# A graph network on one core: edge counts and tile tables of the sort stage, one load of the edge ends, merged compares and split register loads in the adjacency build

## The chip, the cores and the metric

The kernel runs on one core of a Trainium2 chip. The metric is the device time of one execution in microseconds (us); the time before is the median of three runs.

## The reference

Four layers of a graph network over 6,250 nodes with 96 features and 200,000 directed edges (`src`, `dst`, sorted by `dst`). Each layer works on the normalized, rectified features and is added to them:

```python
h = relu(layernorm(x)); x = x + mean_over_edges(h[src] @ W + b, dst)
h = relu(layernorm(x)); x = x + gated(h, edge_attr_32)   # gelu MLP of [h[src], attr], times a sigmoid gate, summed by dst
h = relu(layernorm(x)); x = x + filtered(h, edge_attr_17) # (relu(attr @ W1) @ W2) * h[src], summed by dst
h = relu(layernorm(x)); x = x + gcn(h)                    # 3 rounds of norm * (h @ W)[src], summed by dst
```

## The kernel before

Nodes are padded to 49 blocks of 128 (NB = 49, P = 128), targets also to 25 windows of 256 (NW = 25, WD = 256), and the windows go in pairs, 13 panels of 512 columns (NK = 13). The program is a row of stages; each is one block of code for all engines, which meet at its end. The helpers `chain`, `link` and `step` only add the semaphore waits between DVE's own operations.

*sort* (span 0 to 161 us). SP loads `dst` and `src` as 128 lanes of 1,568 (from L384), DVE finds the 128-node block of each target and whether they ever fall (`bad`, L489). Then 49 passes over all edges (L493 to L501) count, lane by lane, the edges of each target block; PE adds them up (L546 to L548), and DVE turns the counts into tables for the edge passes much later: for each of 1,612 tiles of 128 edges its node block and its first row (`tile_node`, `tile_col`, `tile_row`, L507 to L540), with PE spreading step functions (L552, L557). Beside that ACT's queue loads the node features and all weights (L403 to L432) and waits for them.

*arrange* (161 to 167 us). If the edges are unsorted they are scattered into order; if not, SP writes the pairs (src, dst) in one piece (L607).

*keys* (167 to 884 us). SP loads `src` and `dst` a second time (L969 to L975). DVE packs each edge into one key, from source block, target window and place (L921 to L932), and sorts all keys with a bitonic network: `pair_up` does one step of minima and maxima (L778, L779) over 128 x 2048 keys, `turn_over` has PE transpose them. In between, 8 chunks of one-hot rows (`count_chunk`, L788 to L797: 49 rows by source block, 25 by window) go to PE, which counts the edges of each of 49 x 25 buckets (L1005 to L1014). `place_buckets` (from L799) turns these into places, `describe_tiles` (L854 to L874) into a list of 2,800 parts: groups of up to 128 edges of one bucket, with column and panel of each. At the end each part's edges are gathered, and `lanes` holds for each edge its source (L964) and its target in the window (L965).

*adjacency* (884 to 1775 us). A dense matrix of edge counts is built, source block by source block. For 4 parts at a time DVE compares `lanes` with a constant ramp, 128 wide for the source (L1079) and 256 wide for the target (L1081). PE multiplies the two one-hots of a part into a window of one of 8 PSUM banks (L1100); it loads 16 columns into registers at a time, without range checks. ACT takes the panels in order: for each of 49 blocks it first loads the 13 panel ends, counts of matmuls, into registers (L1113), each with its range checks; then, for each panel, it waits until PE has passed that count, copies the bank out (L1122) and clears the bank of the panel before (L1126), once that one's copy is done. The loop over blocks turns every 8 blocks. DVE loads one value each second group of 4 parts (L1073), the number of banks that must have been cleared, and waits for it. SP sends each panel out (L1155).

After that come the mean layer (to 2250 us), the gated pass over 1,612 tiles (to 5440), the filter pass (to 8250) and the three rounds of the last layer. They use the tile tables and the matrix.

## Time and profile before

| | us |
|---|---|
| median of 3 runs (lowest, highest) | 9491.43 (9485.81, 9510.82) |
| profiled execution, its own time | 9460.62 |
| its span | 9458.9 |

The profile shows one execution on the core. Times are microseconds from the start of the span. PE is TensorE, DVE VectorE, ACT ScalarE, POOL GpSimd, SP SyncE; a name with q is the engine's queue of DMA issues. A row of a timeline gives start, duration, engine, line, operation, destination and sources, and in brackets the idle time ahead of it with what ended that. A row with `x4` joins neighbouring instructions. Durations of pipelined instructions overlap, so the price of one in a series is best read from start to start.

### The profile page before, as it was taken

The numbers are of one execution on the slowest core, as the hardware profiler recorded it, in microseconds if no ns is written. First come the engines' busy times: TensorE is split into PE (matmuls) and PEld (weight loads), VectorE is DVE, ScalarE is ACT, GpSimd is POOL, SyncE is SP. The second block draws the span as 40 slices with busy tenths as digits, with TensorE's granted clock in tenths as the row PEclk, the third lists the DMA queues.
The fourth block names the chain that finished last, engine by engine and source line by source line (L and its number), as shares of the span: only waits on it lengthen the run. The fifth ranks groups of instructions, "written<-read, shape, count | busy, mean of one in ns | idle before, by whom it ended". The sixth has DMA issues, their size and how long they took to land. (4 is left out here: it accounts for less than half of the span.)

```text
span 9458.9 us, 138015 instructions
## 1 busy us (share of the span) xinstructions
PE 6316.6 (67%) x29807; PEld 4290.1 (45%) x29809; DVE 4479.5 (47%) x15862; ACT 1735.8 (18%) x3492; POOL 3236.7 (34%) x3353
## 2 busy tenths in 40 slices
PE   1513777695555555555545558888877888779999
PEld 0511333473333333333333335555555555568777
DVE  6887777614555555555555443333333333342222
ACT  0012777301111111111111111111111111100000
POOL 0003000003444444444444435555555555500000
PEclk9955777797666666666666665665666565679999
DMA  1050322362222222222222311111211111236666
GB/s 35 1 185 32 104 90 90 120 263 72 59 59 59 59 59 59 59 59 59 59 59 59 49 29 34 35 35 35 36 34 35 33 35 34 33 105 258 245 241 234
DMA packets 1052869, 766.23 MB, mean 81 GB/s; under 512 B 869013, under 2 KB 978277, under 8 KB 1033206
## 3 DMA queue, kind: packets, MB, share of 16 engines
q1 hardware_dynamic: 897158, 511.15, 18.7%
q0 software_dynamic: 131808, 243.11, 10.2%
q10 hardware_dynamic: 23776, 10.58, 0.4%
q8 instruction: 43, 0.70, 0.0%
q14 instruction: 84, 0.69, 0.0%
HBM read 659.37 MB, written 143.22 MB: 85 GB/s over the span
## 5 line engine op out<-in xcount | busy, mean ns | idle before, releaser
L1752 POOL DMA_INDIRECT rows<-node_rows_wide,idx_ring x1612 | 1535.2, 952 | 1634.2 <-DMA idx_ring<-sorted_pairs 1160.6
L1752 POOL DMA_INDIRECT rows<-node_rows,idx_ring x1612 | 1530.0, 949 | 1201.2 <-DMA idx_ring<-src_all 704.1
L1801 PE MATMUL ps_sum<-hots,act_ring 128*97 128x128 f32 x3224 | 747.9, 405 | 1496.1 <-DVE hots L1786 1199.5
L1801 PEld LDWEIGHTS ps_sum<-hots,act_ring 128*97 128x97 f32 x3224 | 617.4, 257 | 1879.5 <-DVE accT L1795 1413.3
L1789 DVE TENSOR_SCALAR hots<-iota,lane_all 128x128 f32<-128x128 f32 x1612 | 462.4, 288 | 1803.7 <-remote 1271.7
L1828 PE MATMUL ps_e<-w1e,aT 128*128 128x384 f32 x1612 | 1004.3, 771 | 25.5 <-DVE aT L1863 23.3
L1801 PE MATMUL ps_sum<-hots,msg 128*96 128x128 f32 x3224 | 726.6, 400 | 425.6 <-DVE hots L1789 185.9
L1328 PE MATMUL ps_conv<-conv_rows,adj_ring 128*128 128x288 bf16 x7497 | 940.3, 288 | 47.9 <-DMA adj_ring<-adjacency 25.3
L1795 DVE TENSOR_TENSOR accT<-accT,ps_sum 97x128 f32 (+1 forms) x3224 | 911.0, 283 | 9.6 <-PE ps_sum L1801 4.0
L1328 PEld LDWEIGHTS ps_conv<-conv_rows,adj_ring 128*128 128x128 f16 x7497 | 737.4, 98 | 235.6 <-issue 26.0
L1801 PEld LDWEIGHTS ps_sum<-hots,msg 128*96 128x96 f32 x3224 | 627.0, 259 | 456.7 <-DVE accT L1795 324.9
L1100 PE MATMUL ps_blocks<-dst_hot,src_hot 128*128 128x256 bf16 x2800 | 679.8, 408 | 198.9 <-DVE dst_hot L1081 194.3
L1908 PEld LDWEIGHTS ps_w<-w2w,hid 97*128 97x128 f32 x3224 | 577.3, 269 | 508.2 <-issue 479.0
L1863 DVE STREAM_TRANSPOSE aT<-attr_ring 128x128 f32<-128x128 f32 x403 | 125.7, 312 | 1335.0 <-DMA attr_ring<-sorted_attr 948.0
L1901 PE MATMUL ps_e<-aT,w 18*96 18x512 f32 x806 | 659.6, 910 | 42.1 <-ACT aT L1817 30.8
L1908 PE MATMUL ps_w<-w2w,hid 97*128 97x96 f32 x3224 | 661.1, 370 | 13.1 <-issue 7.5
L1817 ACT ACTIVATE aT<-ps_t 18x512 f32<-18x512 f32 x403 | 235.6, 585 | 2031.8 <-remote 1676.9
L1828 PEld LDWEIGHTS ps_e<-w1e,aT 128*128 128x128 f32 x1612 | 464.4, 317 | 259.7 <-issue 244.5
L1100 PEld LDWEIGHTS ps_blocks<-dst_hot,src_hot 128*128 128x128 bf16 x2800 | 334.1, 119 | 544.7 <-issue 348.3
L1786 DVE TENSOR_SCALAR hots<-iota,lane_all,gate 128x128 f32<-128x128 f32 x1612 | 567.5, 355 | 14.6
L1847 ACT ACTIVATE th<-z,half_gb 128x4 f32<-128x4 f32 x403 | 119.9, 297 | 2372.3 <-DVE z L1880 1245.5
L1081 DVE TENSOR_TENSOR dst_hot<-iota_h,lanes 128x1024 bf16<-128x1024 bf16 x700 | 483.9, 691 | 0.0
(324 smaller groups left out, 6785.8 us busy)
## 6 DMA issues: line engine op xcount, KB each, us to landing
adj_ring<-adjacency SPq DMA_DIRECT2D x144, 2176.0 KB, 7.7
adjacency<-panels SPq DMA_DIRECT2D x588, 128.0 KB, 1.7
idx_ring<-sorted_pairs SPq DMA_DIRECT2D x1612, 1.0 KB
attr_ring<-sorted_attr SPq DMA_DIRECT2D x1612, 16.0 KB
rows<-node_rows_wide,idx_ring POOLq DMA_INDIRECT x1612
attr_ring<-sorted_attr SPq DMA_DIRECT2D x1612, 8.5 KB
rows<-node_rows,idx_ring POOLq DMA_INDIRECT x1612
sorted_attr<-in_edge_attr SPq DMA_DIRECT2D x5, 5000.0 KB
```

The source lines that it names most:

```text
L1081: v.tensor_tensor(dst_hot[:, r, n, :, :], iota_h[:, :, :], lane[1].to_broadcast([P, WD, HK]), ALU.is_equal).then_inc(ends_hot.sem, 1)
L1100: pe.matmul(ps_b[:, dyn(at[j], WD)], src_hot[:, r, j // HK, :, j % HK], dst_hot[:, r, j // HK, :, j % HK], start=False, stop=True, skip_gr ...
L1328: last = pe.matmul(ps[:, d, 0:width], ring[:, c, s * cols + d * P:s * cols + (d + 1) * P], nodes[:, c * CB + s, 0:width], start=(c == 0 an ...
L1752: g.indirect_dma_start(out=rows[:, r, j, 0:width], out_offset=None, in_=table, in_offset=bass.IndirectOffsetOnAxis(ap=idx, axis=0)).then_i ...
L1786: last = v.tensor_scalar(hots[:, r % 2, j, :], iota[:, :], lane, gate[:, r % 3, j:j + 1], ALU.is_equal, ALU.mult)
L1789: last = v.tensor_scalar(hots[:, r % 2, j, :], iota[:, :], lane, None, ALU.is_equal)
L1795: v.tensor_tensor(acc, acc, ps_sum[0:M, ra % 2, j, :], ALU.add).then_inc(added.sem, 1)
L1801: last = pe.matmul(ps_sum[0:M, r % 2, j, :], what(r, j), hots[:, r % 2, j, :], start=True, stop=True)
L1817: a.activation(aT[:, r % 2, :], ps_t[0:kk, r % 2, :], ACT.Copy).then_inc(attrT_kept.sem, 1)
L1828: last = pe.matmul(ps_e[:, r % 2, c, 0:4 * D], aT[:, r % 2, :], w1e[:, 2 * c:2 * c + 2, :].rearrange("p j d -> p (j d)"), start=True, stop ...
L1901: pe.matmul(ps_e[0:D, r % 2, :], w17[:, :], aT[:, r % 2, :], start=True, stop=True).then_inc(edge_mm.sem, 1)
L1908: last = pe.matmul(ps_w[:, r % 2, j, 0:D], hid[:, r % 2, j * P:(j + 1) * P], w2w[:, :], start=True, stop=True)
```

## The change

Six edits go together.

1. The 49 counting passes and PE's sums of them move into the branch of *arrange* that runs for unsorted edges. In *sort* only the verdict on the order is left, with one small matmul. PE's two matmuls over the counts (cleared to zero in *sort*) run in *arrange* in either case.
2. The tile tables come from the bucket counts. The one-hot rows get one more, the upper or lower half of the target window; two small matmuls turn the counts by window into counts by half window, that is by 128-node block. `list_tiles`, two `take_nodes` and two `take_rows` hold DVE's old table operations, each put behind every second step of the first merge that spans all lanes; PE's matmuls for them run between. POOL makes the number tables in *keys*.
3. The ends stay where *sort* loaded them (in memory used later by `accT`), so the second load goes.
4. The list of parts is made on 97 partitions, so that column and panel lie in different ones, with one copy more.
5. `lanes` gets a third row, the target less 128, and the two compares of a group become one over 3 x 128 columns.
6. ACT loads the 13 panel ends as 4, 4 and 5, ahead of panels 0, 4 and 8.

```diff
+ENDS = 1 + WD // P
...
+PANEL_GROUPS = {0: 4, 4: 4, 8: NK - 8}
...
+        lower = sbuf("accT", [P, NP], F32, mid)
+        accT = lower[0:D + 1, :]
+        ends_k = lower[:, NP - 2 * COLS:NP].bitcast(I32).rearrange("p (a b) -> p a b", a=2)
...
-                    chain(v, vec, v.tensor_copy(pairs[:, :, 0], src_i[:, :]))
+                    chain(v, vec, v.tensor_scalar(pairs[:, :, 0], src_i[:, :], N - 1, None, ALU.min))
...
-                    n0 = vec.n
-                    with v.Fori(0, GS) as i:
-                        for k in range(GB):
-                            b = i * GB + k
-                            if k in (0, 3, 6):
-                                v.wait_ge(vec.sem, b + n0)
-                            v.tensor_scalar(mask_h[:, k % 3, :], blk_h[:, :], iota[:, dyn(b, 1)], None, ALU.is_equal,
-                                            ALU.add, accum_out=count[:, dyn(b, 1)]).then_inc(vec.sem, 1)
...
-                    chain(v, counted, v.tensor_copy(bad[:, :], bad[:, :]))
...
+                    v.tensor_copy(bad[:, :], bad[:, :]).then_inc(judged.sem, 1)
+                    v.wait_ge(judged.sem, 2)
                     chain(v, vec, v.tensor_scalar(disorder[:, :], ps[0:1, 6, 0:1], 1.0, None, ALU.min))
-                    chain(v, vec, v.tensor_copy(total[:, :], ps[:, 1, 0:NB]))
-                    chain(v, vec, v.tensor_scalar(tiles_f[:, :], total[:, :], float(P - 1), None, ALU.add))
-                    chain(v, vec, v.tensor_copy(tiles_i[:, :], tiles_f[:, :]))
-                    chain(v, vec, v.tensor_scalar(tiles_i[:, :], tiles_i[:, :], 7, None, ALU.logical_shift_right))
-                    chain(v, vec, v.tensor_copy(tiles_f[:, :], tiles_i[:, :]))
...
-                    chain(v, vec, v.tensor_scalar(tile_no[:, :], tile_no[:, :], start_col[:, 0:1], None,
-                                                  ALU.is_ge))
-                    v.tensor_copy(diag[:, :], diag[:, :]).then_inc(steps_up.sem, 1)
-                    v.wait_ge(columns.sem, 1)
-                    for c in range(4):
-                        cs = slice(c * PC, (c + 1) * PC)
-                        chain(v, vec, v.tensor_scalar(tile_node[:, cs], ps[:, 2 + c, 0:PC], -float(P), None, ALU.add))
-                    chain(v, columns, v.tensor_copy(tile_col[:, :], tile_node[0:1, :]))
...
-                    chain(v, vec, v.tensor_scalar(tile_row[:, :], row_f[:, :], float(PADDED), None, ALU.min))
...
-                    for c in range(4):
-                        last = pe.matmul(ps[:, 2 + c, 0:PC], block_w[:, :], tile_no[:, c * PC:(c + 1) * PC],
-                                         start=True, stop=True)
...
+                    pe.wait_ge(judged.sem, 1)
+                    pe.matmul(ps[0:1, 6, 0:1], bad[:, :], ones_p[:, 0:1], start=True, stop=True).then_inc(judged.sem, 1)
...
+                        with v.Fori(0, GS) as i:
...
+                                v.tensor_scalar(mask_h[:, k % 3, :], blk_h[:, :], iota[:, dyn(b, 1)], None, ALU.is_equal,
+                                                ALU.add, accum_out=count[:, dyn(b, 1)]).then_inc(vec.sem, 1)
...
+                        v.tensor_copy(count[:, :], count[:, :]).then_inc(counted.sem, 1)
+                        v.wait_ge(offsets.sem, 1)
+                        chain(v, vec, v.tensor_copy(total[:, :], ps[:, 1, 0:NB]))
...
                     with v.Else():
                         v.sem_inc(vec.sem, vec.n - n_if)
+                        v.sem_inc(counted.sem, 1)
+
+                @block.tensor
+                def _(pe):
+                    pe.wait_ge(counted.sem, 1)
+                    pe.matmul(ps[:, 0, 0:NB], before[:, :], count[:, :], start=True, stop=True)
+                    pe.matmul(ps[:, 1, 0:NB], ones_p[:, :], count[:, :], start=True,
+                              stop=True).then_inc(offsets.sem, 1)
 
...
+                    g.iota(tile_no, [[1, T]], base=0, channel_multiplier=0,
...
+                    g.memset(block_w[0:NB, :], float(P)).then_inc(made.sem, 1)
+                    g.iota(of_window[0:NB + 1, :], [[0, P]], base=0, channel_multiplier=1,
+                           allow_small_or_imprecise_dtypes=True).then_inc(made.sem, 1)
...
+                    v.tensor_copy(onehots[:, NB, :], dst_half[:, cols])
...
+                    v.wait_ge(made.sem, m0 + ADJ_MADE)
+                    v.sem_inc(passed_v.sem, 1)
                     v.wait_ge(onehot_used.sem, OCN)
+                    step(v, v.tensor_scalar(of_upper[0:NB + 1, :], of_window[0:NB + 1, :], float(NB), None, ALU.is_equal))
+                    link(v, v.tensor_copy(counts[0:NB + 1, 0:NW], ps_c[0:NB + 1, 0:NW]))
+                    link(v, v.tensor_scalar(of_lower[0:NB + 1, :], of_upper[0:NB + 1, :], -2.0, 1.0, ALU.mult, ALU.add))
+                    v.sem_inc(tables_go.sem, 1)
...
+                def list_tiles(v):
+
+                    v.wait_ge(tables_in.sem, 1)
...
+                    link(v, v.tensor_copy(halves[:, :, 1], upper))
+                    link(v, v.tensor_scalar(tiles_f, total, float(P - 1), None, ALU.add))
+                    link(v, v.tensor_copy(tiles_i, tiles_f))
...
+                    link(v, v.tensor_scalar(tile_no, tile_no, start_col, None, ALU.is_ge))
+                    v.sem_inc(tables_go.sem, 1)
...
+                def take_nodes(v, half):
+
+                    v.wait_ge(tables_in.sem, 2 + half)
+                    for c in range(2):
+                        cs = slice((2 * half + c) * PC, (2 * half + c + 1) * PC)
+                        step(v, v.tensor_scalar(tile_node[:, cs], ps_n[:, c, 0:PC], -float(P), None, ALU.add))
+                    settle(v)
+                    if half:
+                        link(v, v.tensor_copy(tile_col[:, :], tile_node[0:1, :]))
+                    v.sem_inc(tables_go.sem, 1)
...
+                def take_rows(v, half):
+
+                    v.wait_ge(tables_in.sem, 4 + half)
+                    for c in range(2):
+                        cs = slice((2 * half + c) * PC, (2 * half + c + 1) * PC)
+                        step(v, v.tensor_tensor(row_f[:, cs], row_f[:, cs], ps_n[0:1, c, 0:PC], ALU.subtract))
+                    settle(v)
+                    if half:
+                        link(v, v.tensor_scalar(tile_row[:, :], row_f, float(PADDED), None, ALU.min))
+                    else:
+                        v.sem_inc(tables_go.sem, 1)
+
+                table_steps = [lambda v: take_rows(v, 1), lambda v: take_rows(v, 0), lambda v: take_nodes(v, 1),
+                               lambda v: take_nodes(v, 0), list_tiles, lambda v: None]
...
-                    to, count = part_to[:, 0, :], part_to[:, 1, :]
-                    packed = work[0:1, 0:T2]
-                    link(v, v.tensor_tensor_scan(packed, keep[0:1], table[0:1, :, 2], 0.0, ALU.mult, ALU.add))
-                    link(v, v.tensor_copy(to, packed))
-                    link(v, v.tensor_scalar(count, to, 12, None, ALU.logical_shift_right))
-                    step(v, v.tensor_scalar(to, to, 4095, None, ALU.bitwise_and))
+                    packed = work[0:97, 0:T2]
+                    link(v, v.tensor_tensor_scan(packed, keep[0:97], table[0:97, :, 2], 0.0, ALU.mult, ALU.add))
+                    step(v, v.tensor_copy(part_col, packed[0:1]))
+                    link(v, v.tensor_copy(part_panel, packed[96:97]))
+                    step(v, v.tensor_scalar(part_panel, part_panel, 12, None, ALU.logical_shift_right))
+                    step(v, v.tensor_scalar(part_col, part_col, 4095, None, ALU.bitwise_and))
...
-                    chain(v, vec, v.memset(src_k[96:P, LAST:COLS], 2 * NP))
-                    chain(v, vec, v.memset(dst_k[96:P, LAST:COLS], 0))
-                    v.wait_ge(made.sem, m0 + ADJ_MADE)
+                    v.wait_ge(made.sem, m0 + 1)
...
-                    v.wait_ge(sort_in.sem, 96)
...
+                    link(v, v.tensor_scalar(piece, dst_k, LOG_P, 1, ALU.logical_shift_right, ALU.bitwise_and))
+                    step(v, v.tensor_copy(dst_half, piece))
+                    settle(v)
...
                         for j in reversed(range(LOG_SN)):
                             cur = pair_up(v, cur, 0, 1 << j, False)
+                            if not flip and j % 2 == 0:
+                                table_steps[j // 2](v)
...
-                    link(v, v.tensor_copy(lanes[:, 1, :], part_keys))
+                    step(v, v.tensor_copy(lanes[:, 1, :], part_keys))
+                    link(v, v.tensor_scalar(lanes[:, 2, :], part_keys, float(P), None, ALU.subtract))
...
-                    sp.wait_ge(vec.sem, v0 + 2)
-                    for t, a in ((src_k, src_in), (dst_k, dst_in)):
-                        lanes = a[0:(P - 1) * COLS].rearrange("(p j) -> p j", j=COLS)
-                        last = a[(P - 1) * COLS:E].rearrange("(p j) -> p j", p=1)
-                        sp.dma_start(t[0:96, :], lanes[0:96, :]).then_inc(sort_in.sem, 16)
-                        sp.dma_start(t[96:P - 1, :], lanes[96:P - 1, :]).then_inc(sort_in.sem, 16)
-                        sp.dma_start(t[P - 1:P, 0:LAST], last).then_inc(sort_in.sem, 16)
...
                         count(c)
+                    pe.wait_ge(tables_go.sem, 1)
+                    pe.matmul(ps_p[:, P:P + NW], of_lower[0:NB + 1, :], counts[0:NB + 1, 0:NW], start=True, stop=True)
+                    pe.matmul(ps_p[:, 2 * P:2 * P + NW], of_upper[0:NB + 1, :], counts[0:NB + 1, 0:NW], start=True,
+                              stop=True).then_inc(tables_in.sem, 1)
...
+                    for n in range(4):
+                        pe.wait_ge(tables_go.sem, n + 2)
+                        of = block_w[0:NB, :] if n < 2 else gap_col
+                        for c in range(2):
+                            last = pe.matmul(ps_n[0:P if n < 2 else 1, c, 0:PC], of,
+                                             tile_no[:, (n % 2 * 2 + c) * PC:(n % 2 * 2 + c + 1) * PC], start=True, stop=True)
+                        last.then_inc(tables_in.sem, 1)
...
-                            lane = [lanes[:, k, dyn(q * GK + n * HK, HK)].unsqueeze(1) for k in range(2)]
-                            v.tensor_tensor(src_hot[:, r, n, :, :], iota_h[:, 0:P, :],
-                                            lane[0].to_broadcast([P, P, HK]), ALU.is_equal)
-                            v.tensor_tensor(dst_hot[:, r, n, :, :], iota_h[:, :, :],
-                                            lane[1].to_broadcast([P, WD, HK]), ALU.is_equal).then_inc(ends_hot.sem, 1)
+                            lane = lanes[:, :, dyn(q * GK + n * HK, HK)].unsqueeze(2)
+                            v.tensor_tensor(end_hot[:, r, n, :, :, :],
+                                            iota_h[:, :, :].unsqueeze(1).to_broadcast([P, ENDS, P, HK]),
+                                            lane.to_broadcast([P, ENDS, P, HK]), ALU.is_equal).then_inc(ends_hot.sem, 1)
...
-                        ends = nc.values_load_multi_w_load_instructions(
-                            panel_end[0:1, dyn(i * NK, NK)], [ACTE], min_val=1, max_val=T2)[1]
                         for k in range(NK):
+                            if k in PANEL_GROUPS:
+                                ends = nc.values_load_multi_w_load_instructions(
+                                    panel_end[0:1, dyn(i * NK + k, PANEL_GROUPS[k])], [ACTE], min_val=1, max_val=T2)[1]
+                                ends = dict(zip(range(k, NK), ends))
```

## Rows read from the trace of the kernel before

**Rows 1.** The page, its first line.

```profile
span 9458.9 us, 138015 instructions
```

**Rows 2.** Windows by stage: length, busy by engine, clock, DMA share, GB/s.

```profile
0.00:161.00 161.00, 12.61 (x22) 4.42 (x23) 113.72 (x153) 0.04 (x2) 5.81 (x14) 1.00 0.13 31
161.00:884.00 723.00, 210.04 (x1824) 201.17 (x1824) 561.39 (x1154) 43.45 (x63) 57.30 (x57) 0.74 0.21 69
884.00:1775.00 891.00, 682.74 (x2807) 335.10 (x2808) 686.81 (x1408) 628.92 (x1275) 76.12 (x42) 0.72 0.27 92
```

**Rows 3.** Groups by line, 0 to 200 us.

```profile
L498 DVE TENSOR_SCALAR_CACHE_REDUCE mask_h<-blk_h,iota 128x1568 bf16<-128x1568 bf16 x49 | 88.2, 1844 | 4.0 <-DVE mask_h L498 3.5 <-DVE bad L489 0.4
```

**Rows 4.** Timeline of the sort stage.

```profile
39.82 1.79 DVE L489 TENSOR_REDUCE bad<-mask 128x1 f32<-128x1568 f32 x1
...
135.93 0.21 DVE L507 COPY total<-ps_sort 128x49 f32<-128x49 f32 x1
...
147.08 2.42 DVE L534 TENSOR_SCALAR tile_node<-ps_sort 128x403 f32<-128x403 f32 x4 [5.83 <-PE ps_sort L552]
...
161.09 0.34 SPq L607 DMA_DIRECT2D sorted_pairs<-pairs  x1
```

**Rows 5.** Timeline, ACT's DMA queue in the sort stage.

```profile
46.90 0.44 ACTq L431 DMA_DIRECT2D w1e<-in_L_gnn_gW  x1
```

**Rows 6.** Windows, sort stage: length, busy by engine, clock, DMA share, GB/s.

```profile
50.00:52.00 2.00, 0.00 (x0) 0.00 (x0) 2.00 (x3) 0.00 (x0) 0.00 (x0) 1.00 0.00 0
```

**Rows 7.** Timeline of the keys stage, its start.

```profile
167.05 0.14 POOL L724 IOTA lane_no<- 128x1 int32 x1 [160.36 <-POOLq L568]
...
171.38 0.46 DVE L919 MEMSET keys<- 128x480 f32 x1 [0.17 <-DVE sign L918]
190.19 0.98 DVE L922 TENSOR_SCALAR keys<-ends_k 128x1568 int32<-128x1568 int32 x1 [18.35 <-DMA ends_k<-in_dst]
...
194.11 1.79 DVE L926 TENSOR_TENSOR keys<-keys 128x1568 int32<-128x1568 int32 x1
...
203.51 5.97 DVE L794 TENSOR_SCALAR shared<-src_b 128x196 bf16<-128x196 bf16 x49
```

**Rows 8.** Timeline of the keys stage, DVE, later.

```profile
451.03 1.23 DVE L778 TENSOR_TENSOR keys<-keys 128x1024 f32<-128x1024 f32 x1
...
535.95 1.60 DVE L868 CAST accT<-ends_k 1x2800 int32<-1x2800 f32 x1
...
881.64 1.75 DVE L965 CAST lanes<-keys 128x3072 bf16<-128x3072 int32 x1
```

**Rows 9.** Groups by line, the adjacency build.

```profile
L1079 DVE TENSOR_TENSOR src_hot<-iota_h,lanes 128x512 bf16<-128x512 bf16 x700 | 297.8, 425 | 201.4 <-ACT ps_blocks L1126 175.9 <-PE ps_blocks L1100 22.0 <-remote 0.7
```

**Rows 10.** Timeline of ACT, end of block 26 to start of 28.

```profile
1370.02 0.68 ACT L1122 ACTIVATE panels<-ps_blocks 128x512 f16<-128x512 f32 x1
...
1371.02 0.36 ACT L1122 ACTIVATE panels<-ps_blocks 128x128 f16<-128x128 f32 x1
1371.18 0.70 ACT L1126 ACTIVATE ps_blocks<-zeros 128x512 f32<-128x512 f32 x1
1376.99 0.60 ACT L1122 ACTIVATE panels<-ps_blocks 128x512 f16<-128x512 f32 x1 [5.12 <-PE ps_blocks L1100]
...
1389.12 0.69 ACT L1126 ACTIVATE ps_blocks<-zeros 128x512 f32<-128x512 f32 x1
1392.98 0.60 ACT L1122 ACTIVATE panels<-ps_blocks 128x512 f16<-128x512 f32 x1 [3.17 <-PE ps_blocks L1100]
```

**Rows 11.** Timeline of DVE and of PE in the build.

```profile
1226.14 0.42 DVE L1079 TENSOR_TENSOR src_hot<-iota_h,lanes 128x512 bf16<-128x512 bf16 x1
1226.47 0.69 DVE L1081 TENSOR_TENSOR dst_hot<-iota_h,lanes 128x1024 bf16<-128x1024 bf16 x1
1227.08 0.42 DVE L1079 TENSOR_TENSOR src_hot<-iota_h,lanes 128x512 bf16<-128x512 bf16 x1
...
1227.49 7.79 PE L1100 MATMUL ps_blocks<-dst_hot,src_hot 128*128 128x256 bf16 x32 [0.90 <-DVE dst_hot L1081]
```

More of the change, by code:

```diff
@@ L233, in graph_kernel @@
         act = sem("act")
+        judged = sem("judged")
         counted = sem("counted")
+        tables_go = sem("tables_go")
+        tables_in = sem("tables_in")
         offsets = sem("offsets")
-        steps_up = sem("steps_up")
-        columns = sem("columns")
         tails = sem("tails")
@@ L374, in graph_kernel @@
             assert (PADDED - E) % ZR == 0 and (PADDED - E) // ZR <= P
-            PC = T // 4
-            assert T % 4 == 0 and PC <= 512
             ps_ctx = sort_ctx.enter_context(nc.psum_tensor("ps_sort", [P, 8, 512], F32))
@@ L473, in _ @@
                     chain(v, vec, v.memset(ones_c[:, :], 1.0))
+                    chain(v, vec, v.memset(count[:, :], 0.0))
                     chain(v, vec, v.memset(st_a[:, :, :, :], 0.0))
@@ L509, in _ @@
-                    chain(v, vec, v.tensor_copy(tiles_i[:, :], tiles_f[:, :]))
-                    chain(v, vec, v.tensor_scalar(tiles_i[:, :], tiles_i[:, :], 7, None, ALU.logical_shift_right))
-                    chain(v, vec, v.tensor_copy(tiles_f[:, :], tiles_i[:, :]))
-                    for end, size, start in ((t_end, tiles_f, t_start), (e_end, total, e_start)):
-                        chain(v, vec, v.tensor_tensor_scan(end[:, :], ones_c[:, 0:NB], size[:, :], 0.0,
-                                                           ALU.mult, ALU.add))
-                        chain(v, vec, v.tensor_tensor(start[:, :], end[:, :], size[:, :], ALU.subtract))
@@ L544, in _ @@
                     pe.wait_ge(made.sem, MADE)
-                    pe.wait_ge(counted.sem, 1)
-                    pe.matmul(ps[:, 0, 0:NB], before[:, :], count[:, :], start=True, stop=True)
-                    pe.matmul(ps[0:1, 6, 0:1], bad[:, :], ones_p[:, 0:1], start=True, stop=True)
-                    pe.matmul(ps[:, 1, 0:NB], ones_p[:, :], count[:, :], start=True,
-                              stop=True).then_inc(offsets.sem, 1)
-                    pe.wait_ge(steps_up.sem, 1)
-                    for c in range(4):
-                        last = pe.matmul(ps[:, 2 + c, 0:PC], block_w[:, :], tile_no[:, c * PC:(c + 1) * PC],
-                                         start=True, stop=True)
-                    last.then_inc(columns.sem, 1)
-                    pe.wait_ge(columns.sem, 2)
-                    for c in range(4):
-                        last = pe.matmul(ps[0:1, 2 + c, 0:PC], gap_col[:, :], tile_no[:, c * PC:(c + 1) * PC],
-                                         start=True, stop=True)
-                    last.then_inc(columns.sem, 1)
+                    pe.wait_ge(judged.sem, 1)
+                    pe.matmul(ps[0:1, 6, 0:1], bad[:, :], ones_p[:, 0:1], start=True, stop=True).then_inc(judged.sem, 1)
             def is_unsorted(eng):
@@ L676, in stmp @@
                     return sbuf(name, shape, dt, ctx)
-                ends_k = stmp("ends_k", [P, 2, COLS], I32)
                 src_k, dst_k = ends_k[:, 0, :], ends_k[:, 1, :]
                 work = ends_k[:, :, :].rearrange("p a b -> p (a b)").bitcast(F32)
-                src_b = stmp("src_b", [P, COLS], BF16)
-                dst_w = stmp("dst_w", [P, COLS], BF16)
+                lane_space = lanes[:, :, :].rearrange("p c t -> p (c t)")
+                src_b, dst_w, dst_half = (lane_space[:, k * COLS:(k + 1) * COLS] for k in range(3))
+                numbers = lane_space[:, 3 * COLS:3 * TP].bitcast(F32)
+                tile_no = numbers[0:NB, 0:T]
+                block_w, of_window, of_upper, of_lower = (numbers[:, T + k * P:T + (k + 1) * P] for k in range(4))
+                assert T + 4 * P <= 3 * (TP - COLS) // 2
+                row_f = tile_row[:, :].bitcast(F32)
+                PC = T // 4
+                assert T % 4 == 0 and PC <= 512
+                by_block = [spare[:, k * (NB + 1):(k + 1) * (NB + 1)] for k in range(10)]
+                total, tiles_f, tiles, t_end, t_start, e_end, e_start, ones_b, counts, stairs = by_block
+                tiles_i = tiles.bitcast(I32)
+                squares = [spare[0:NB, (10 + k) * (NB + 1):(10 + k) * (NB + 1) + NB] for k in range(4)]
+                gap, gap_step, diag, diag2 = squares
+                start_col, gap_col = stairs[0:NB, 0:1], stairs[0:NB, 1:2]
                 both_keys = stmp("keys", [P, 2 * SN])
```

107 lines of the change are left out of this document (53 added, 54 removed).

## The prediction

> **What bounds the kernel now.** The page gives the span; the profiled execution took 9460.62 us, 1.7 us more than its span [rows 1] and 0.3% under the median of 9491.43 us. 0.3% is also about what a measurement of this kernel can tell from no change. I make the sum against the profiled execution and take it off the median. The windows by stage come next [rows 2]: the change touches the first 161 us, the keys up to 884 us and the build of the adjacency up to 1775 us. The passes behind it keep every instruction, so 7,684 of the 9,459 us can't move. In the first window DVE is busy 113.72 of 161 us, in the second 561.39 of 723: DVE's own list of work sets the end there, and what leaves or joins DVE counts nearly in full. In the third no engine is full: DVE 686.81, PE 682.74 and ACT 628.92 of 891 us. There one must ask who waits for whom.
>
> **The build's pace is ACT's.** The groups by line show DVE held up 201.4 us, 175.9 of them by ACT's clears [rows 9]. What holds ACT itself is in its timeline [rows 10], which names PE as releaser; the regular spacing speaks otherwise. A block of 128 source nodes takes 13 copies and 13 clears. From the first copy (1376.99) to the last clear (1389.12) is 12.13 us, and the clear takes half a microsecond more (a copy and a clear go from 1370.02 to 1371.02), so 12.65 us of work. Then ACT stands still: 5.12 us ahead of 1376.99, 3.17 ahead of 1392.98. The starts of all 49 blocks repeat two values, about 17.95 and 16.0 us apart (12 blocks have the short gap; five, at the turns of the loop, have some 3 us more). Edges fall unevenly into the blocks; a wait for PE would scatter. What is the same in each block is the load of its 13 panel ends into registers, which must be done ahead of the first copy. I read the gap as that load.
>
> **Edge counts by lane, and the tables, leave the first stage.** The 49 passes take 88.2 us of DVE [rows 3], and the tables follow. The stage ends when SP's write of the pairs starts at 161.09 [rows 4], 1.5 us after DVE's last operation. With the counts gone DVE has its verdict on the order soon after the sum that starts at 39.82 and takes 1.79. Late next are ACT's loads of weights: the last is issued at 46.90 [rows 5], DMA moves nothing after 50 us [rows 6], and I put its last byte at about 48.8, so the write starts at about 50.3. Gain 110.8. The two matmuls of the counts now stand in the next stage, where PE waits for nothing but a count of a semaphore; the pairs take from 161.09 to 167.05 there, which covers them. SP, ACT and POOL are moved past nothing else.
>
> **Second load of the ends.** Keys begin at 167.05 [rows 7]; the first operation on the ends starts at 190.19, after 18.35 us of waiting for DMA. Without the load there remain the small operations up to the fill at 171.38 (0.46): from 170.05, that is 1.8 us, and 0.4 around them. 23.1 becomes 2.2: gain 20.9. SP's six issues go too; its clearing of the bucket starts moves up and nobody waits for it.
>
> **What the keys stage gets on DVE.** The half bit of the target: two passes at 0.98 as at 190.19, 2.0. One more copy in each of 8 counting chunks at 0.12 (49 in 5.97), 1.0. The number tables that POOL now makes in this stage run beside the 13 us of key building, in which DVE needs only the lane number; 1.0 in case. Three small operations in placing the buckets at 0.2, as at 135.93, 0.7. The new waits: DVE waits there for POOL's tables, finished some 200 us before, and PE for the copied counts, with the sums that the placing needs queued behind; that is in the 0.7. The tables themselves: the small operations from 135.93 until PE starts, 5.83 ahead of 147.08, are 5.3; four reads of PSUM 2.42, four subtractions the same, and two passes over 1612 columns at 1.0 [rows 4]: 12.1. PE's part is costed at nothing: before, DVE waited 5.83 and about as much again for 8 matmuls each; now four at a time run under two merge steps, each a minimum of 1.23 us and a maximum of the same [rows 8]. Without that cover it would be 11.5. The longer description of parts adds a copy on one partition, 1.6, the third lane row a pass over 3072 columns, 1.75 [rows 8]. Together 20.2. Outside the build: −110.8 − 20.9 + 20.2 = **−111.5**.
>
> **The merged compares.** 512 and 1024 elements now start 0.33 and 0.61 us after one another, 0.94 in all [rows 11]. If the price is a fixed part and one per element, 1536 take 0.33 + 2 × 0.28 = 0.89; the fixed part saved is 0.05 of 0.94. DVE saves some 35 us that it then waits for ACT: nothing on the path. The cover is ACT's pace: 14.3 groups a block come to 13.4 us, ACT's block to 17.9.
>
> **The load in three pieces.** The trace has no row for a register load; I bound it. A clear can be handed over once the copy before it is done, so the load can start about when copy 12 of the block is done, 1370.70 [rows 10], and it ends by 1376.99: 6.3 us for 13 values (4.3 in the short blocks). Let *a* be what one load costs apart from its values. Three loads cost 6.3 + 2*a*. Each can hide under what is already handed over: 1.05 us at the block's start (1370.70 to the end of the last clear), about 1.35 in the middle (a clear, a copy and a clear, less the part gone). Visible are then 6.3 + 2*a* − 3.75 against 5.3 now (the gap from 1371.70): gain 2.75 − 2*a* a block. With *a* = 0, 49 blocks give 135 us. The other end comes from DVE, which loads one value every second group, every 1.88 us, and shows no gap [rows 11]: with a value at 0.4 (5 us over 13) and the issue of four compares in the same time, *a* is below about 1.3, which gives 0.15 a block, −7. No row is nearer to one end; I take the middle, *a* = 0.65: 1.45 a block, **−71**. ACT's block is then 16.5, above PE's: 32 matmuls in 7.79 [rows 11], 57 a block, 13.9. So ACT still sets the pace.
>
> A rule speaks against the split: the Trainium skill, page "DMA: Bandwidth & Descriptors", section "Latency and other measured facts", gives a load into registers a floor of about 0.6 us, to be shared by loading several at once. By it two more loads would cost an estimated 1.2 us a block, 59 in all, if nothing hid them; the sum would be −111.5 + 59. My sum goes by the rows instead.
>
> **Sum:** −111.5 − 71 = −182.5; 9491.4 − 182.5 = **9309 us**.
>
> **Rivals.** (a) *The split hides nothing.* If ACT doesn't run ahead within a block, only the first load hides its 1.05 us, as now, and the gap grows by 2*a*: with the same 0.65, 1.3 a block, 64 us. For it: each copy also waits for PE, and such a wait may hold what is behind it. Against it: the last clear starts 0.16 us after the last copy (1371.02, 1371.18), so it had been handed over. With *a* from 0 to 1.3 it gives 9380 to 9507, in the middle 9444. Chance 0.12. (b) *The loads hide altogether* and PE becomes the bound: 49 × (17.9 − 13.9) = 196, 9184. For it: the clears that come earlier also free DVE. Against it: three loads can't come below 2.5 us visible by the sum above. Chance 0.06. (c) *Slower:* the merged compare, one operand of which is now spread over four dimensions, falls to the rate of the full-width operation at 194.11, 1568 elements in 1.79 [rows 7]. 1536 would take 1.75, a group 0.94 → 1.75; 700 groups 1225 us against the build's 891: +334 − 111.5, 9714. It decides from 1.15 us a group (16.5 over 14.3), and makes up for the gains from 1.43. Against it: the two compares of now have the same runs of four values and the same broadcast and go at 0.6 ns an element. Chance 0.03. (d) *The counts still run*, if the edges are taken as unsorted: SP's write of the pairs in one piece [rows 4] is the sorted branch. Without the first gain the time is 9491.4 − 20.9 + 20.2 − 71 = 9420. Chance 0.01.
>
> **Numbers.** Forecast 0.78. Its own range: *a* from 0 to 1.3 gives 9245 to 9373, with some 10 us either way for the median. The range goes from 9238 into the fast end of (a), to 9395; (b), the rest of (a), (c) and (d) stay out, 0.2. Faster by over 0.3% (below 9463): all but (c) and the third of (a) with *a* above 0.85, 0.93; within 0.3%: that third, 0.04; slower: (c), 0.03.
>
> **What would show it.** Right: no pass over the 49 blocks; the pairs written at 50 us; the first key operation 2 us after the stage begins; the tables' operations in the first full merge without waits for PE; in the build merged compares of 0.9 us, and in each ACT block three short gaps that sum to 2.5 to 4.5. Wrong: one gap a block as long as before, or gaps of equal length at all three places that sum to over 5.3 (a); PE without idle time (b); compares above 1.15 us with DVE without idle time (c).

## The result and the profile after

The changed kernel takes 9290.25 us (median of 8 runs, 9268.96 to 9332.51), the kernel before 9481.13 us (8 runs, 9471.77 to 9510.82): a ratio of 0.9796, 95% interval 0.9775 to 0.9816. That is 191 us, against 182.5 forecast. The profiled execution took 9310.88 us, span 9309.1.

The windows of the three stages that the change touches, cut where the stages now begin and end (length, busy PE, PEld, DVE, ACT, POOL, granted clock, DMA share, GB/s):

```profile
0.00:50.50 50.50, 0.19 (x2) 0.12 (x3) 14.18 (x27) 0.04 (x2) 2.82 (x11) 1.00 0.40 99
56.90:774.05 717.15, 223.98 (x1844) 206.32 (x1844) 579.60 (x1196) 43.31 (x63) 65.33 (x61) 0.74 0.19 65
774.05:1566.30 792.25, 676.65 (x2807) 332.60 (x2808) 631.40 (x701) 636.29 (x1273) 79.69 (x40) 0.80 0.31 104
```

Against [rows 2] the first stage is 50.5 us long in place of 161, the keys stage is as long as it was, and the build is 792 us in place of 883. DVE's busy time in the first stage went from 113.72 to 14.18.

The end of the first stage, in the timeline:

```profile
40.33 1.79 DVE L473 TENSOR_REDUCE bad<-mask 128x1 f32<-128x1568 f32 x1
...
42.67 0.15 DVE L478 TENSOR_SCALAR disorder<-ps_sort 1x1 int32<-1x1 f32 x1 [0.37 <-PE ps_sort L484]
...
47.33 0.44 ACTq L420 DMA_DIRECT2D w1e<-in_L_gnn_gW  x1
50.51 0.34 SPq L532 DMA_DIRECT2D sorted_pairs<-pairs  x1
...
50.88 0.66 PE L587 MATMUL ps_sort<-count,before 128*128 128x49 f32 x2 [8.24 <-DVEq L582]
...
51.34 0.63 PE L588 MATMUL ps_sort<-count,ones_p 128*128 128x49 f32 x2
```

The sum that judges the order ends at 42.12, the verdict is there at 42.67, and no pass over the 49 blocks follows it. The pairs are written at 50.51 in place of 161.09 [rows 4], behind ACT's last load of weights, issued at 47.33. PE's two sums of the counts run beside that write.

The start of the keys stage:

```profile
56.93 0.13 POOL L689 IOTA lane_no<- 128x1 int32 x1 [53.23 <-POOLq L493]
...
58.54 1.25 POOL L697 TENSOR_SCALAR_AFFINE_SELECT src_all<-src_all 49x49 f32<-49x49 f32 x1
58.80 0.91 DVE L951 TENSOR_SCALAR keys<-accT 128x1568 int32<-128x1568 int32 x1
59.75 2.31 DVE L952 CAST lanes<-keys 128x1568 bf16<-128x1568 int32 x1
59.76 1.47 POOL L699 IOTA lanes<- 49x1612 f32 x1
61.20 2.24 POOL L701 IOTA tile_row<- 1x1612 f32 x1
61.98 2.29 DVE L953 TENSOR_SCALAR keys<-keys 128x1568 int32<-128x1568 int32 x1
...
64.30 0.98 DVE L954 TENSOR_SCALAR keys<-accT 128x1568 int32<-128x1568 int32 x1
```

The first operation on the ends starts 1.87 us after the stage, where it was 23.14 [rows 7]. But the two operations behind it take 2.31 and 2.29 us instead of the 0.98 that the same forms take at 64.30. POOL's number tables run in those microseconds.

The table operations inside the first full merge, DVE's timeline:

```profile
333.18 1.22 DVE L751 TENSOR_TENSOR keys<-keys 128x1024 f32<-128x1024 f32 x1
334.36 0.10 DVE L839 MEMSET h<- 128x50 f32 x1
...
338.09 1.05 DVE L857 TENSOR_SCALAR lanes<-lanes,h 49x1612 f32<-49x1612 f32 x1
339.29 1.22 DVE L750 TENSOR_TENSOR keys<-keys 128x1024 f32<-128x1024 f32 x1
```

From 334.36 to 339.29 they stand between two merge steps without a wait. The groups by line show the same for the other four pieces: L865 2.1 us, L868 0.99, L876 2.1, L879 0.99, none with idle time ahead of it.

In the build, the limits by which its length is read here (first and last row that frame it), and ACT's timeline from the end of one block over the next:

```profile
774.05 0.27 DVE L1108 MEMSET no_lanes<- 128x256 uint32 x1 [0.63 <-PEq L624]
...
1566.33 5.32 POOL L1291 MEMSET mean_hT<- 1x6272 f32 x1 [710.63 <-SPq L1273]
```

```profile
1213.26 0.63 ACT L1168 ACTIVATE ps_blocks<-zeros 128x512 f32<-128x512 f32 x1
1214.94 0.60 ACT L1164 ACTIVATE panels<-ps_blocks 128x512 f16<-128x512 f32 x1 [1.05 <-PE ps_blocks L1140]
...
1218.42 0.62 ACT L1168 ACTIVATE ps_blocks<-zeros 128x512 f32<-128x512 f32 x1
1219.70 0.60 ACT L1164 ACTIVATE panels<-ps_blocks 128x512 f16<-128x512 f32 x1 [0.66 <-PE ps_blocks L1140]
...
1223.18 0.62 ACT L1168 ACTIVATE ps_blocks<-zeros 128x512 f32<-128x512 f32 x1
1225.05 0.60 ACT L1164 ACTIVATE panels<-ps_blocks 128x512 f16<-128x512 f32 x1 [1.26 <-PE ps_blocks L1140]
...
1229.21 0.62 ACT L1168 ACTIVATE ps_blocks<-zeros 128x512 f32<-128x512 f32 x1
1230.29 0.60 ACT L1164 ACTIVATE panels<-ps_blocks 128x512 f16<-128x512 f32 x1 [0.45 <-PE ps_blocks L1140]
```

These rows answer to [rows 10]. The one gap of 5.12 us has become three: 1.05 at the start of the block (1214.94), 0.66 ahead of the fifth panel, 1.26 ahead of the ninth, 2.97 together. The block that starts at 1214.94 is the one of 1376.99 in [rows 10]: 15.35 us to the next start in place of 15.99, with the short gap behind it in both. Blocks with the long gap behind them took 17.95 or some 18.2. Of those away from the turns of the loop most take between 15.93 and 16.84 now (the block before, from 1198.70, takes 16.24), and the five whose own ends are aligned, so that their gaps are short, 14.6 to 14.9.

What fills these gaps has rows of its own. Beside the copies and clears the profile lists, as `ACTq`, the instructions of ACT's sequencer, those on registers among them. By source line it gives their count, their shortest, median and longest duration in ns, and the first and last start. For the load of the panel ends ahead of 1376.99, in the kernel before:

```profile
L1113 ACTq FUSED_REGOPS  x14: 69/147/147, 1370.7 to 1376.6; - x14
L1113 ACTq SEQ_ASSERT  x13: 18/18/18, 1374.1 to 1376.8; - x13
L1113 ACTq TENSOR_LOAD <-accT x1: 3050/3050/3050, 1370.8 to 1370.8; - x1
...
L1073 DVEq TENSOR_LOAD <-accT x350: 299/306/1001, 884.0 to 1759.5; - x175
```

The load of 13 values takes 3.05 us, and 13 pairs of check instructions follow, one every 0.22 us, up to 1376.8; the copy starts at 1376.99. The load runs from 1370.8 beside the copy of 1371.02 and the clear of 1371.18 [rows 10], which had been handed over. The last line has DVE's loads of one value in the same kernel: 0.306 us in the median. In the changed kernel the three loads of the block from 1214.94 take 0.99, 1.00 and 1.38 us:

```profile
L1155 ACTq TENSOR_LOAD <-accT x1: 988/988/988, 1212.9 to 1212.9; - x1
L1155 ACTq TENSOR_LOAD <-accT x1: 1003/1003/1003, 1217.7 to 1217.7; - x1
L1155 ACTq TENSOR_LOAD <-accT x1: 1377/1377/1377, 1222.4 to 1222.4; - x1
```

The groups by line:

```profile
L1140 PE MATMUL ps_blocks<-end_hot 128*128 128x256 bf16 x2800 | 673.7, 409 | 114.6 <-DVE end_hot L1120 107.5 <-issue 6.0
L1120 DVE TENSOR_TENSOR end_hot<-iota_h,lanes 128x1536 bf16<-128x1536 bf16 x700 | 631.1, 963 | 158.0 <-ACT ps_blocks L1168 85.6 <-PE ps_blocks L1140 70.3 <-remote 0.7
```

DVE's idle time ahead of its compares is 158.0 us, with PE's buffers now named for 70.3 of it; before, it was 201.4 with 22.0 for PE [rows 9]. ACT still leads, but PE and DVE are close behind.

Where the 191 us are: the start of the pairs' write moved by 110.6 us, the stage of that write is 0.46 longer (from its start to POOL's first instruction in keys), keys 0.15 longer, the build (1566.33 − 774.05 = 792.28 against 882.63) 90.35 shorter. That is 200.3 us. In the profiled executions the passes behind the build are 50.6 us longer than before. Those passes kept their instructions. The two profiled executions together lie 41 us off their medians, the one after 20.6 above and the one before 20.5 below. If that distance lies in the passes, which no run shows, 9 are left, within the interval of the ratio, 0.2% to either side.

### The profile page after: what moved, and what is told of

The parts are those of the page before. It is cut to its first block and busy times, and to the rows that moved or that the text cites. A ratio compares the mean times of both kernels' runs of the same rounds, so it can differ in the third digit from the quotient of the medians.

```text
span 9309.1 us, 136660 instructions
## 1 busy us (share of the span) xinstructions
PE 6259.9 (67%) x29811; PEld 4261.5 (46%) x29813; DVE 4348.0 (47%) x15078; ACT 1741.4 (19%) x3492; POOL 3241.0 (35%) x3354
## 5 line engine op out<-in xcount | busy, mean ns | idle before, releaser
L1870 PE MATMUL ps_e<-w1e,aT 128*128 128x384 f32 x1612 | 984.0, 757 | 24.8 <-issue 24.8
L1140 PE MATMUL ps_blocks<-end_hot 128*128 128x256 bf16 x2800 | 673.7, 409 | 114.6 <-DVE end_hot L1120 107.5
L1120 DVE TENSOR_TENSOR end_hot<-iota_h,lanes 128x1536 bf16<-128x1536 bf16 x700 | 631.1, 963 | 158.0 <-ACT ps_blocks L1168 85.6
L1140 PEld LDWEIGHTS ps_blocks<-end_hot 128*128 128x128 bf16 x2800 | 331.6, 118 | 456.9 <-issue 238.0
```

Source lines behind the costliest of these rows:

```text
L1120: v.tensor_tensor(end_hot[:, r, n, :, :, :], iota_h[:, :, :].unsqueeze(1).to_broadcast([P, ENDS, P, HK]), lane.to_broadcast([P, ENDS, P, H ...
L1140: pe.matmul(ps_b[:, dyn(at[j], WD)], src_hot[:, r, j // HK, :, j % HK], dst_hot[:, r, j // HK, :, j % HK], start=False, stop=True, skip_gr ...
L1870: last = pe.matmul(ps_e[:, r % 2, c, 0:4 * D], aT[:, r % 2, :], w1e[:, 2 * c:2 * c + 2, :].rearrange("p j d -> p (j d)"), start=True, stop ...
```

## The experiments

Each starts from the changed kernel. "Build" is read in each trace as above, from the clearing of `no_lanes` to the first operation of the next stage. Each is read in one trace. Traces whose build code is the same differ by 0.6 to 1.7 us: 791.61 in e8 against 792.28 in the changed kernel, 718.26 in e9 against 719.93 in e5, 720.49 in e10 against 719.85 in e7.

| run | edit | build, us | gap ahead of most blocks |
|---|---|---|---|
| before | | 882.63 | 5.12 |
| changed | | 792.28 | 1.05 and two inside |
| e1 | one load of 13 ends | 881.99 | 5.12 |
| e2 | e1, rows of 16 words | 808.44 | 3.09 |
| e3 | e1, no range checks | 755.84 | 2.33 |
| e4 | two compares | 796.82 | 1.05 and two inside |
| e5 | 13 loads of one | 719.93 | none that repeats |
| e6 | 4, 4 and 5, rows of 16 words | 738.76 | 0.38 |
| e7 | e1 with e2 and e3 | 719.85 | none that repeats |

**e1, the split undone.**

```diff
-PANEL_GROUPS = {0: 4, 4: 4, 8: NK - 8}
+PANEL_GROUPS = {0: NK}
```

> The changed kernel with one edit undone: ACT loads all 13 panel ends of a block at once again. Theory (the split load makes the whole gain of the build): the build, from the clearing of no_lanes to the first operation of the next stage, goes from 792 us back to 880 to 885, one gap a block of 5.1 us (3.2 in every fourth) and no gap inside; the time is 0.9 to 1.0% above the changed kernel's. Rival (the merged compare has a part in it, since PE waited for DVE): the build comes to 855 to 875.

The build is 881.99 us, 0.6 less than before, and ACT's timeline has the old gaps:

```profile
1194.79 0.60 ACT L1164 ACTIVATE panels<-ps_blocks 128x512 f16<-128x512 f32 x1 [5.14 <-PE ps_blocks L1140]
...
1210.79 0.60 ACT L1164 ACTIVATE panels<-ps_blocks 128x512 f16<-128x512 f32 x1 [3.17 <-PE ps_blocks L1140]
```

The time is 0.989 of the kernel before (0.9843 to 0.9937), 0.96% above the changed kernel's 0.9796. So the split makes the gain of the build, and with one load the merged compare does nothing for the time.

**e2, the ends of a block at multiples of 64 bytes.** Before, block i's 13 words begin at 52 x i bytes.

```diff
-panel_end[0:1, dyn(i * NK + k, PANEL_GROUPS[k])]
+panel_end[0:1, dyn(i * 16 + k, PANEL_GROUPS[k])]
```

> As e1, and the 13 ends of a block lie in rows of 16 words, so that each block's ends begin at a multiple of 64 bytes. Theory (the short gap of every fourth block comes from where its 13 words of 4 bytes begin: 52 bytes a block, a multiple of 16 in every fourth): all 49 gaps are 3.2 us, the build 36 x 1.95 = 70 us shorter than in e1, 810 to 815. Rival (it comes from the place in the loop over 8 blocks): no gap changes, 880 to 885.

Away from the turns of the loop every block now has a gap of 3.1 to 3.4 us, with the same 13 ends in one load, and that load takes 1.09 us in place of 3.05 (its sequencer row is the last line):

```profile
1209.10 0.60 ACT L1165 ACTIVATE panels<-ps_blocks 128x512 f16<-128x512 f32 x1 [3.11 <-PE ps_blocks L1141]
...
1225.00 0.60 ACT L1165 ACTIVATE panels<-ps_blocks 128x512 f16<-128x512 f32 x1 [3.09 <-PE ps_blocks L1141]
...
1240.90 0.60 ACT L1165 ACTIVATE panels<-ps_blocks 128x512 f16<-128x512 f32 x1 [3.09 <-PE ps_blocks L1141]
...
L1156 ACTq TENSOR_LOAD <-accT x49: 1017/1093/3200, 774.6 to 1561.8; - x49
```

The build falls by 73.6 us to 808.44, near the 810 to 815 of the theory; the place within the loop's eight blocks does not make the short gap. That the gap is the load, and not a wait for PE, is shown by this: PE's work is the same, only addresses moved, and the load's own row shrank by as much as the gap, 2.0 us.

**e3, no range checks.** The values are raised to 0 one by one, at the waits.

```diff
-    [ACTE], min_val=1, max_val=T2)[1]
+    [ACTE], min_val=1, max_val=T2, skip_runtime_bounds_check_because=...)[1]
...
-a.wait_ge(block_mm.sem, ends[k])
+a.reg_alu(at_least, ends[k], 0, ALU.max)
+a.wait_ge(block_mm.sem, a.snap(at_least))
```

> As e1, but the 13 ends are loaded without range checks (two sequencer instructions a value), and each is raised to at least 0 by one register operation at the wait that uses it. Theory (the price of the load is half words, half checks: 0.22 us a word of reading not aligned, the rest the checks): the gap falls by 1.5 to 3 us, to 2 to 3.6, the build to 780 to 830. Rival 1 (the price is the reading of the words): the gap stays above 4.3, build above 850. Rival 2 (it is the checks alone): the gap falls below 1.5 and PE or DVE sets the pace, build below 770.

```profile
1181.20 0.60 ACT L1167 ACTIVATE panels<-ps_blocks 128x512 f16<-128x512 f32 x1 [2.33 <-PE ps_blocks L1140]
...
1196.35 0.60 ACT L1167 ACTIVATE panels<-ps_blocks 128x512 f16<-128x512 f32 x1 [2.33 <-PE ps_blocks L1140]
...
1209.93 0.60 ACT L1167 ACTIVATE panels<-ps_blocks 128x512 f16<-128x512 f32 x1 [0.76 <-PE ps_blocks L1140]
...
L1156 ACTq TENSOR_LOAD <-accT x49: 1086/3049/7449, 773.6 to 1510.9; - x49
```

The gap falls from 5.12 to 2.33: 26 check instructions of the sequencer less ahead of the first copy (and one more that raises a value), 2.8 us. The load itself keeps its 3.05 us. The build, 755.84, is below the expected 780 to 830: the blocks with the aligned ends come to uneven gaps between 0.36 and 1.26, so there the load is no longer all that sets the pace. Words and checks both cost, as the theory had it: 3.05 us for reading 13 values, 1.09 where the first is aligned, and some 2.8 for their checks.

**e4, the merged compare undone.**

```diff
-v.tensor_tensor(end_hot[:, r, n, :, :, :], ...)
+v.tensor_tensor(src_hot[:, r, n, :, :], iota_h[:, 0:P, :], lane[0]..., ALU.is_equal)
+v.tensor_tensor(dst_hot[:, r, n, :, :], iota_h[:, :, :], lane[1]..., ALU.is_equal)
```

> The changed kernel with the merged compare undone: two compares a group, 512 and 1024 wide, pitch 0.94 us in place of 0.875; the third lane row is still made. Theory (ACT sets the pace): the build stays within 5 us of 792. Rival (with ACT's block at 16 us, DVE's 13.4 us a block and its exchange with PE over two buffers share in the pace): the build is 15 to 45 us longer.

The build is 796.82, 4.5 us longer, which is more than traces of one code differ by: the theory, at its edge. The time is 0.9802 of the kernel before (0.9763 to 0.9841), not to be told from the changed kernel's. With the split, two compares give 882.63 − 796.82 = 85.8 us, and the merge the last 4.5.

**e5, thirteen loads of one value**, to measure what a load costs apart from its values.

```diff
-PANEL_GROUPS = {0: 4, 4: 4, 8: NK - 8}
+PANEL_GROUPS = {k: 1 for k in range(NK)}
```

> The changed kernel with the 13 panel ends loaded one by one, each ahead of its panel, range checks kept. Measures the fixed price a of a load. With a = 0.3 us (from the gain of 2.1 us a block measured against the 2.75 - 2a of the prediction) a single load costs some 0.8 us, less than the 1.0 us of copy and clear that it can hide under: no gap at a block's start above 0.6, and PE and DVE set the pace, build 700 to 745 us. Rival (a load has a floor of 0.6 us and the value comes on top, over 1.05 together): every panel waits, build above 760 us.

The build takes 719.93 us, in the theory's range. Away from the turns of the loop blocks start 14.3 us apart in the mean, from 13.1 to 16.0; no gap repeats (those at a block's start lie unevenly between 0 and 1.4, above the 0.6 of the theory), and PE and DVE are close to full, with 646 and 602 of some 693 us (groups by line, from 800 us on; the last line is the sequencer's):

```profile
L1140 PE MATMUL ps_blocks<-end_hot 128*128 128x256 bf16 x2708 | 646.1, 409 | 47.3 <-DVE end_hot L1120 37.0 <-issue 8.7
L1120 DVE TENSOR_TENSOR end_hot<-iota_h,lanes 128x1536 bf16<-128x1536 bf16 x675 | 601.8, 959 | 89.0 <-ACT ps_blocks L1168 57.8 <-PE ps_blocks L1140 30.7
...
L1155 ACTq TENSOR_LOAD <-accT x637: 271/285/903, 773.2 to 1486.7; - x160
```

Thirteen loads with their checks hide under 13 copies and clears. A load of one value takes 0.285 us in the median, and its two check instructions follow.

**e6, the split load with rows of 16 words** (the edit of e2).

> The changed kernel (loads of 4, 4 and 5) with the ends of a block in rows of 16 words. Theory: every block looks like the fourth ones of the changed kernel, gap at the start 0.45, inside 0.6, but PE and DVE then hold the pace more often: 15.0 to 15.5 us a block, build 745 to 770. Rival (the pace of 15.4 in the fourth blocks is already that of PE and DVE, and the others would have to wait as well): build 775 to 792.

738.76, less than either expected range. The gap at the start of a block is 0.38 in most blocks, the one ahead of the ninth panel 0.53 (0.8 in every eighth block), and the one ahead of the fifth lies unevenly between 0 and 0.8. I had taken the 15.4 of the fourth blocks for nearer to PE's pace than it is.

**e7, one load, rows of 16 words, no checks** (e2 and e3 together).

> One load of 13 ends a block, rows of 16 words, no range checks, raised to 0 at the wait. Theory (words and checks add up): the gap of 2.3 us in e3 loses the 1.95 of the unaligned reading and PE sets the pace at 13.9 us a block or somewhat less, build 690 to 725 against 756 in e3. Rival (DVE's and PE's exchange over two buffers holds the pace near that of the fourth blocks of e3 with what follows them, 14.5): build 725 to 750.

719.85: the same as e5 within what traces of one code differ by, through another way of getting ACT's loads out of the path. Away from the turns of the loop the starts are 14.2 us apart in the mean; the prediction had 13.9 for PE's own work.

**e8, two orders of the first stages.** ACT's wait for its loads of weights goes one stage on; POOL's tables wait for the first chunk of one-hots.

```diff
-                    a.wait_ge(stored.sem, 16 * len(loads))
...
+                    g.wait_ge(onehot_ready.sem, 1)
                     g.iota(tile_no, [[1, T]], base=0, channel_multiplier=0,
```

> The changed kernel with two orders changed: ACT waits for its loads of weights in the stage that writes the pairs, not at the end of the sort stage, and POOL makes the number tables of the tile lists only after the first chunk of one-hots, not beside the key building. Theory: the pairs' write starts at 44 to 46 us instead of 50.5 (DVE's verdict at 42.8 and the end of the stage 1.5 us on), and the two key operations that took 2.3 us beside POOL's iota take 0.98, keys stage 2.5 us shorter. Rival: the end of the sort stage waits for something else, SP's stores or POOL, and stays above 48; or DVE's two long operations are slow for another reason and stay at 2.3.

```profile
42.46 0.15 DVE L477 TENSOR_SCALAR disorder<-ps_sort 1x1 int32<-1x1 f32 x1 [0.37 <-PE ps_sort L483]
...
47.26 0.44 ACTq L420 DMA_DIRECT2D w1e<-in_L_gnn_gW  x1
49.13 0.34 SPq L531 DMA_DIRECT2D sorted_pairs<-pairs  x1
...
58.22 0.98 DVE L956 CAST lanes<-keys 128x1568 bf16<-128x1568 int32 x1
59.11 0.97 DVE L957 TENSOR_SCALAR keys<-keys 128x1568 int32<-128x1568 int32 x1
```

Half of the theory falls. The pairs' write moves by 1.4 us only, to 49.13, though DVE's verdict is there at 42.6. What it stands behind is ACT's issuing itself: the last of its loads is issued at 47.26. The other half holds: the two operations take 0.98 and 0.97, and the keys stage is 2.2 us shorter (714.9 against 717.1).

**e9 and e10, what the experiments point to.** e9 takes the single loads of e5, the orders of e8, and lets SP issue the loads of weights from the 21st on. e10 is the same with the load of e7.

```diff
-                    for dst, src in loads:
+                    for dst, src in loads[:20]:
...
+                    for dst, src in loads[20:]:
+                        sp.dma_start(dst, src).then_inc(stored.sem, 16)
```

> The changed kernel with the loads one by one (e5), the two orders of e8, and the second half of the weight loads (16 or so of 42 stay on neither: from the 21st on) issued by SP, idle from 12.5 us on, so that ACT is done issuing before DVE's verdict. Theory: in e8 the end of the sort stage waited for ACT's issuing (last issue at 47.3, stage end 1.5 on); with it shared the pairs are written at 44 to 45 us; build 720, keys stage 715; together 78 to 82 us below the changed kernel, ratio to the kernel before 0.970 to 0.973. Rival (the end of the sort stage is SP's or DMA's): the pairs stay at 48 to 49.

> As e9, but with one load of 13 ends a block in rows of 16 words, without range checks, raised to 0 at the wait (e7). Theory: with the loads hidden either way PE and DVE set the pace, so build 720 and the same time as e9 within 0.3%. Rival (the checks on ACT cost where they are hidden too): 5 to 15 us less than e9.

```profile
42.82 0.15 DVE L480 TENSOR_SCALAR disorder<-ps_sort 1x1 int32<-1x1 f32 x1 [0.37 <-PE ps_sort L486]
...
44.48 0.37 SPq L534 DMA_DIRECT2D sorted_pairs<-pairs  x1
```

Now the pairs are written at 44.48 (e9, whose rows these are), 1.5 us after the verdict, so ACT's issuing was what the stage ended on. The build of e9 is 718.26 us, its keys stage 714.9. e9 takes 0.972 of the kernel before on its chip (0.9694 to 0.9746; medians 9093.17 and 9346.06), as expected, e10 0.9736 (0.971 to 0.9761), the same within 0.3%. Both beat the changed kernel's 0.9796.

## Why the prediction was right, and where a step was off

The predicted 9309 us lie 19 above the measured 9290, and the terms show where. That the sum came so close owes something to luck: its second largest term stood in the middle of a wide range, and the stages of the two traces gained 200.3 us against 182.5 forecast.

- *Counts and tables out of the first stage.* Forecast −110.8, measured −110.6. What is late next was named rightly, ACT's loads, but the reason only in part: I put the end at the last byte's landing. e8 and e9 show that the landing is worth 1.4 us and the issuing the 4.6 behind it.
- *Second load.* −20.9 forecast, −21.3 measured.
- *What keys gets.* The stage was to be 0.7 us shorter and is 0.15 longer. The table operations are 11.1 us (4.9 + 2.1 + 1.0 + 2.1 + 1.0) against 12.1, and PE's part is hidden as costed. The step that failed is "1.0 in case" for POOL's tables beside the key building: they cost 2.64, in two operations of DVE at 2.3 us in place of 0.98, and e8 gets most of it back.
- *Merged compares.* The pitch of a group without waits is 0.87 to 0.88 against the 0.89 worked out. "Nothing on the path" holds for one load (e1: 0.6 us) and is off by 4.5 us with three (e4): the cover that the prediction named, ACT's pace, had become thin.
- *The load in three pieces.* This is the term that was mis-sized: −71 forecast, −85.8 without the merged compare and −90.35 with it. The mechanism is the one named, by e1 (the split makes the gain), by e2 and e3 (the gap is made of reading words and of checking them) and by the sequencer's rows. Wrong is the sentence that the trace has no row for a register load: it has one for each, 3.05 us for ACT's 13 values and 0.306 for DVE's one, and the second puts *a* at about 0.3 or less, where the sum allowed 1.3, if a load costs ACT what it costs DVE. The load was rightly read to start when copy 12 is done (1370.8 against 1370.70). The short gap stands ahead of 11 blocks, not 12. Of the form 2.75 − 2*a* the blocks at ACT's pace show 17.95 − 15.95 = 2.0, so *a* comes to about 0.38 rather than the 0.65 taken as the middle. By the rows the two further loads cost 0.99 + 1.00 + 1.38 − 3.05 = 0.32 us together, some 0.5 with the register instruction ahead of each (from 1217.6 to 1217.7), so an estimate of *a* from them is 0.25. The difference from 0.38 would lie in how much was hidden, which the sum also assumed; no run separates the two. Not 49 x 2.0 = 98 but 90 came of it, unevenly: past the first blocks, those with the short gap behind them became 0.35 or 0.65 us shorter, those that begin with aligned ends some 3.3, those at the loop's turns 3.2 to 3.9.
- *The floor of a load into registers.* The Trainium skill, page "DMA: Bandwidth & Descriptors", section "Latency and other measured facts", gives such a load a floor of some 0.6 us, to be spread by unrolling. This trace differs, and it decides: in e5 the loads of one value take 0.285 us in the median and 0.271 at the least. The 59 us that the floor would have cost here didn't appear, and thirteen loads of one value were faster than one of thirteen (719.93 against 881.99), because each ran under work already handed over.
- *Rivals.* (a) is out: the split hides most. (b) is not what this change did, but e5 and e7 reach it, and it is worth 163 us against the kernel before, not 196: the turns of the loop and the exchange of PE and DVE stay. (c) is out by the pitch of 0.87 to 0.88, (d) by the missing passes.

## What to carry to other kernels

An idle time of constant length that a profile puts down to another engine may be the engine's own sequencer, as it was here. Read the sequencer's rows of the source line, its register loads and range checks, which give the price directly; spread them over work that is already handed over, and test it by moving addresses or leaving out checks rather than by adding up busy time. When a stage loses its longest list, see also what the queue of a side engine has still to issue, not only what has to land.

## What the runs showed that I had not expected

- *Where the words begin.* Thirteen words loaded into ACT's registers cost about 2.0 us less when they begin at a multiple of 16 bytes from the row's start (a load of 1.09 us in place of 3.05; gaps of 3.17 and 5.12 in one kernel, and 3.09 in most blocks of e2). How a load is read that makes this so, no run here shows.
- *Range checks.* 26 check instructions cost 2.8 us of ACT's gap (e1 against e3). By their rows a pair takes 0.147 and 0.018 us, and one pair follows the other after 0.22.
- *POOL beside DVE.* Two of DVE's operations on one operand took 2.3 us in place of 0.98 while POOL wrote its ramps, and 0.98 with POOL moved (e8). Just before, POOL's selection at 58.54 took 1.25, in the kernel before 0.22, while DVE's operation of 58.80 took 0.91, so there POOL seems to have waited. The Trainium skill, page "SBUF — State Buffer", section "Who interferes with whom", says that copies, casts and operations with a scalar in DVE's faster two-port modes and POOL lock one another out for whole instructions, and that the order of issue decides which of them waits. On the locking the trace agrees: less the 0.98 of their own work the two long operations end their waits at 61.08 and 63.29, where POOL's ramps end (61.23 and 63.44 by their rows, which are rough). The order of issue is not shown: by its row the selection began 0.26 us before the operation that it seems to have waited for.
